# Attention values in groups of 8 and 4 heads, reciprocals turned through a projection bank, heads turned in pairs

## What was changed

Self-attention values are multiplied in groups of 8 heads, cross-attention values in groups of 4, in odd steps; two heads' scores and the previous two heads' transposes stand together in even steps. An output bank is used whole (512 columns). The reciprocals of 16 or 4 heads are spread by GpSimd, turned in four transposes into a projection bank as a unit of the table (`n1`, `m0` to `m3`), copied out by ScalarE, and VectorE multiplies 512 columns at once. `probs` has 4 slots for 2 and `probsT` 12 for 6. The table of units is reordered, the layer norms have two input buffers for one, and GpSimd's other operations are placed by step.

```diff
-    (0, "q0", -1), (1, "k0", -1), (2, "q1", -1), (3, "k1", -1), (7, "o2", -2), (8, "v0", -1),
-    (9, "v1", -1), (10, "q2", -1), (11, "xT", 1), (12, "k2", -1), (13, "qq", 1), (14, "q3", -1),
-    (15, "xqT", -2), (16, "kk", 1), (17, "ffn", -2), (18, "v2", -1), (19, "vv", 1), (20, "v3", -1),
-    (21, "k3", -1), (22, "ctxT", 0), (23, "o1", 0), (29, "x1T", 0),
+    (0, "q0", -1), (1, "q1", -1), (3, "m3", -2), (4, "k2", -1), (8, "o2", -2), (9, "xT", 1), (11, "q2", -1),
+    (12, "qq", 1), (13, "q3", -1), (14, "kk", 1), (15, "k3", -1), (16, "v2", -1), (17, "xqT", -2), (19, "n1", 0),
+    (19, "vv", 1), (20, "v3", -1), (21, "ffn", -2), (21, "ctxT", 0), (23, "o1", 0), (24, "m0", -1), (24, "k0", 0),
+    (25, "k1", 0), (27, "m1", -1), (27, "v0", 0), (28, "v1", 0), (29, "x1T", 0), (30, "m2", -1),
 ]
 
-EARLY = ("k0", "v0", "k1", "v1", "k2", "v2", "k3", "v3")
-EARLY_STEP = 24
-MIDDLE_STEPS = (16, 19)
-O2_STEPS = (4, 5, 6, 7)
+GROUP_TURNED = {"n1": 8, "m0": 16, "m1": 20, "m2": 24, "m3": -4}
+EARLY = ("k2", "v2", "k3", "v3")
+EARLY_STEP = 26
+MIDDLE_STEPS = (14, 16)
+O2_STEPS = (5, 6, 7, 8)
 LOOP_FROM, LOOP_TO = 3, NB - 1
-OUT_USES = 2 + H // 2
+OUT_USES = 1 + H // 4
+HEAD_SLOTS, COPY_SLOTS = 4, 12
...
+def group_of(t):
+    size = 8 if t % STEPS < H else 4
+    return t - t % size, t - t % size + size
...
+    return t % COPY_SLOTS if t < 24 else t % 8
...
-    return (t // 8 if t < H else (t - H) // 2) % 2
+    return 0 if t < H else (1 + (t - H) // 4) % 2
...
-        probs = sb("probs", [P, 2, SC])
-        probsT = sb("probsT", [P, 6, SC])
+        probs = sb("probs", [P, HEAD_SLOTS, SC])
+        probsT = sb("probsT", [P, COPY_SLOTS, SC])
...
+            def spread(i, first):
+                heads = 16 if first % STEPS < H else 4
+                use, _, _ = out_use(i, first)
+                o = out_parity(first)
+                wait_alone(pool, recip_h_ready, use + 1)
+                if not isinstance(use, int) or use > 1:
+                    wait_alone(pool, out_taken, use if heads == 16 else use - 1)
+                nc.gpsimd.tensor_copy(
+                    recip[:, o].rearrange("p (a d) -> p a d", a=2 * heads),
+                    recip_h[:, o, 0:2 * heads].unsqueeze(2).to_broadcast([P, 2 * heads, H * H // heads]),
+                ).then_inc(recip_ready, 1)
...
+                elif what in GROUP_TURNED:
+                    act.wait_ge(full, before + 1)
+                    nc.scalar.copy(recip[:, out_parity(GROUP_TURNED[what])], pb[:]).then_inc(taken, 1)
...
-                        wait(act, turned, n - 1)
+                        wait(act, turned, n - 3)
...
-                    if head := head_of(i, t - 2):
-                        use, _, last = out_use(i, t - 2)
-                        if last:
-                            heads, o = 8 if head[0] == 1 else 2, out_parity(t - 2)
-                            act.wait_ge(recip_h_ready, use + 1)
-                            wait(act, out_taken, use - 1)
-                            nc.scalar.copy(
-                                recip[:, o].rearrange("p q (h d) -> p q h d", h=heads),
-                                recip_h[:, o, :, 0:heads].unsqueeze(3).to_broadcast([P, QT, heads, P // heads]),
-                            ).then_inc(recip_ready, 1)
-                    if head_of(i, t - 4):
-                        use, _, last = out_use(i, t - 4)
-                        if last:
-                            act.wait_ge(out_full, use + 1)
-                            o = out_parity(t - 4)
-                            nc.scalar.copy(recipT[:, o], out_bank[o][:, T:2 * T]).then_inc(recipT_ready, 1)
...
+            def invert(i, first, size):
+                kind, _, h, n = head_of(i, first)
+                use, _, last = out_use(i, first)
+                wait_alone(dve, probs_ready, n + size)
+                of = sums[:, kind - 1, h:h + size]
+                if kind == 1:
+                    dst = recip_h[:, out_parity(first), 2 * h:2 * (h + size)]
+                    done = nc.vector.reciprocal(dst.rearrange("p (q j e) -> p q j e", q=QT, e=2),
+                                                of.rearrange("p (e j) q -> p q j e", e=2))
+                else:
+                    dst = recip_h[:, out_parity(first), 0:2 * size]
+                    done = nc.vector.reciprocal(dst.rearrange("p (j q e) -> p j q e", q=QT, e=2),
+                                                of.rearrange("p (j e) q -> p j q e", e=2))
+                if last:
+                    done.then_inc(recip_h_ready, 1)
+            def divide_values(i, what):
+                first = GROUP_TURNED[what]
+                o = out_parity(first)
+                wait_taken(dve, i, what)
+                p = (first % STEPS - H) // 2
+                dst = y1T[:] if what == "n1" else y2T[:, p:p + 2]
+                halves = [a.rearrange("p (k t) -> p k t", k=2) for a in (out_bank[o][:], recip[:, o])]
+                nc.vector.tensor_tensor(dst, *halves, ALU.mult).then_inc(out_taken, 1)
+            def copy_turned(i, t, n):
+                dve.wait_ge(turned, n + 1)
+                wait(dve, pv_done, slot_free(i, t))
+                nc.vector.tensor_copy(probsT[:, copy_slot(t)], probsT_bank[t % 2][:, 0:SC]).then_inc(turned_copied, 1)
...
+                    if t % 2 == 0:
+                        for u in (t, t + 1):
+                            if head := head_of(i, u):
+                                masked_max(u, head)
+                        for u in (t - 2, t - 1):
+                            if head := head_of(i, u):
+                                copy_turned(i, u, head[3])
+                        first, end = group_of(t - 1)
+                        if end == t and head_of(i, first):
+                            invert(i, first, end - first)
+                    for what in units_at(i, t - 1):
+                        if what in GROUP_TURNED:
+                            divide_values(i, what)
...
+                    pe.wait_ge(recip_ready, out_use(i, first)[0] + 1)
+                    for c in range(2 * QT):
+                        done = nc.tensor.transpose(pb[:, c * P:(c + 1) * P],
+                                                   recip[:, out_parity(first), c * P:(c + 1) * P], ident[:])
...
             def times_v(i, t):
@@ -971,56 +1013,45 @@
                 kind, b, h, n = head_of(i, t)
                 use, first, _ = out_use(i, t)
                 ob = out_bank[out_parity(t)]
-                size = 4 if kind == 1 else 2
+                size = 8 if kind == 1 else 4
                 pe.wait_ge(turned_copied, n + size)
                 if first:
-                    wait(pe, out_taken, use - 1)
+                    wait(pe, out_taken, use if kind == 1 else use - 1)
 
                 if kind == 1 and h == 0:
                     wait_taken(pe, i, "vv", back=1)
                 if kind == 2 and h % 8 == 0:
-                    wait_taken(pe, i, f"v{h // 4}")
-                    wait_taken(pe, i, f"v{h // 4 + 1}")
-                for kt, (lo, plo, phi) in enumerate(((0, 0, T), (P, T, SC))):
-                    for g in range(h, h + size):
+                    for m in (0, 1):
+                        wait_taken(pe, i, f"v{h // 4 + m}", back=1 if h < 8 else 0)
+                step = 8 if kind == 1 else 2
+                for g0, kt in [(g0, kt) for g0 in range(h, h + size, step) for kt in range(2)]:
+                    lo, plo, phi = ((0, 0, T), (P, T, SC))[kt]
+                    for g in range(g0, g0 + step):
                         if kind == 1:
 
                             j, e = g % 4, g % 8 // 4
-                            r, m, opens, closes = 32 * j, 32, e == 0, e == 1
+                            r, m, opens, closes, col = 32 * j, 32, e == 0, e == 1, g // 8 * T
                             v = v1[:, kt, g // 8 * 4 + j, 32 * e:32 * e + 32]
                         else:
-                            r, m, opens, closes = D2 * (g % 2), D2, True, True
+                            r, m, opens, closes, col = D2 * (g % 2), D2, True, True, g % 4 // 2 * T
                             v = v2[:, kt, g * D2:(g + 1) * D2]
-                        done = nc.tensor.matmul(ob[r:r + m, lo:T], v, probsT[:, copy_slot(t + g - h), plo:phi],
+                        done = nc.tensor.matmul(ob[r:r + m, col + lo:col + T], v, probsT[:, copy_slot(t + g - h), plo:phi],
                                                 start=opens and kt == 0, stop=closes and kt == 1,
                                                 skip_group_check=True)
                 done.then_inc(pv_done, size)
 
-            def turn_recip(i, t):
-                use, _, last = out_use(i, t)
-                if last:
-                    pe.wait_ge(recip_ready, use + 1)
-                    ob = out_bank[out_parity(t)]
-                    for q in range(QT):
-                        done = nc.tensor.transpose(ob[:, T + q * P:T + (q + 1) * P], recip[:, out_parity(t), q],
```

(172 more changed lines are left out.)

53 lines of the change are left out of this document (25 added, 28 removed).

## What the kernel has to compute

```python
x = layernorm(x + self_attention(x))            # 16 heads of 16 channels, causal; q and k rotated by an angle per head
x = layernorm(x + cross_attention(x, ctx))      # 16 heads of 64 channels, causal, linear position bias
x = layernorm(x + ffn(x))                       # one linear layer on int8-quantised rows
# each attention: softmax(q @ k.T * scale + mask) @ v for each head, heads joined, one output projection
```

## Baseline

| what | value |
|---|---|
| median of 3 runs (lowest to highest) | 1201.58 us (1199.75 to 1201.69) |
| the profiled execution's own time, its span | 1198.16 us, 1196.1 us |
| mean granted TensorE clock, as a share of full speed | 0.983 |
| TensorE matmuls busy (share of the span) | 1099.9 us (92%) |
| VectorE, ScalarE, GpSimd busy | 844.4 us (71%), 826.4 us (69%), 189.9 us (16%) |
| chain that ended last, by engine | TensorE 69%, VectorE 15%, issue 9%, DMA 3% |

### Profiler output for the unedited kernel

One profiled execution on the slowest core, in us unless ns is written; L12 is line 12 of the kernel. 1 busy time (PEld: TensorE's weight loads), 2 busy tenths in 40 slices (PEclk: granted clock), 3 DMA queues, 4 the chain that ended last, 5 costly groups with the idle time before them and its releaser, 6 DMA issues.

```text
span 1196.1 us, 30394 instructions
## 1 busy us (share of the span) xinstructions
PE 1099.9 (92%) x8920; PEld 866.4 (72%) x8920; DVE 844.4 (71%) x3450; ACT 826.4 (69%) x2952; POOL 189.9 (16%) x214
## 2 busy tenths in 40 slices
PE   3578999999999999999999999999999999999984
PEld 3467687877868687786868778686877778786763
DVE  4636767677867767777776778777677777768564
ACT  3557777687766768676776867677686767776561
POOL 2020112020211202021120202112020211201011
PEclk9798999999999999999999999999999999999997
DMA  8560706034070703406070340707034070700000
GB/s 262 64 84 14 98 2 86 22 50 59 13 93 0 88 18 49 58 13 93 0 95 11 49 58 13 93 0 96 10 50 57 13 93 0 89 9 10 2 9 10
DMA packets 95445, 57.94 MB, mean 48 GB/s; under 512 B 5872, under 2 KB 94192, under 8 KB 95344
## 3 DMA queue, kind: packets, MB, share of 16 engines
q1 hardware_dynamic: 94912, 56.92, 32.1%
q10 hardware_dynamic: 432, 0.01, 0.0%
HBM read 40.13 MB, written 16.78 MB: 48 GB/s over the span
## 4 chain that ended last, share of the span: by engine, by line
PE 69%; DVE 15%; issue 9%; DMA 3%; ACT 1%; SPq 1%; DVEq 1%; POOL 0%; POOLq 0%
PE proj_bank L835 13%; PE probsT_bank L964 10%; PE score_bank L954 10%; PE proj_bank L927 9%; PE proj_bank L843 9%; PE out_bank L994 8%; DVE masked L722 5%; PE out_bank L1006 3%; PE proj_bank L850 3%; PE score_bank L940 3%; DVE probsT L732 3%; DMA k_st<-parts_dram 2%; DVE neg_max L722 2%; PE proj_bank L827 1%; DVE ln_s L639 1%
## 5 line engine op out<-in xcount | busy, mean ns | idle before, releaser
L554 ACT ACTIVATE probs<-masked,neg_max 128x128 f32<-128x128 f32 (+1 forms) x1024 | 458.8, 451 | 273.3 <-DVE neg_max L722 254.6
L732 DVE COPY probsT<-probsT_bank 128x384 f32<-128x384 f32 x512 | 283.2, 553 | 25.2 <-issue 16.6
L964 PE MATMUL probsT_bank<-ident,probs 128*128 128x128 f32 x1536 | 252.7, 280 | 10.9 <-ACT probs L554 6.6
L722 DVE CUSTOM_DVE_ANT_0 masked<-score_bank,mask 128x128 f32<-128x128 f32 (+1 forms) x512 | 160.8, 352 | 123.4 <-PE score_bank L940 120.4
L722 DVE CUSTOM_DVE_ANT_0 masked<-score_bank,alibi 128x128 f32<-128x128 f32 (+1 forms) x512 | 161.1, 352 | 113.7 <-PE score_bank L954 111.2
L964 PEld LDWEIGHTS probsT_bank<-ident,probs 128*128 128x128 f32 x1536 | 175.7, 142 | 64.4 <-issue 39.7
L554 ACT ACTIVATION_READ_ACCUMULATOR probs<-masked,neg_max 128x1 f32 x1024 | 194.5, 190 | 0.0
L994 PE MATMUL out_bank<-probsT,v 128*32 128x256 f32 (+3 forms) x2048 | 166.5, 335 | 0.7 <-DVE probsT L732 0.7
L954 PE MATMUL score_bank<-k,q 64*128 64x128 f32 (+1 forms) x1024 | 118.5, 349 | 26.2 <-DVE neg_max L722 24.0
L994 PEld LDWEIGHTS out_bank<-probsT,v 128*32 128x32 f32 (+1 forms) x2048 | 88.8, 122 | 62.5 <-issue 29.3
L927 PE MATMUL proj_bank<-wo_s,y2T 128*128 128x256 f32 x512 | 121.5, 382 | 0.0
(11 more groups left out here) (111 smaller groups left out, 2003.7 us busy)
## 6 DMA issues: line engine op xcount, KB each, us to landing
parts_dram<-parts SPq DMA_DIRECT2D x32, 384.0 KB, 3.3
q_st<-parts_dram SPq DMA_DIRECT2D x96, 128.0 KB, 5.6
k_st<-parts_dram SPq DMA_DIRECT2D x96, 128.0 KB, 9.8
x_in<-in_x SPq DMA_DIRECT2D x16, 256.0 KB, 4.3
c_in<-in_ctx SPq DMA_DIRECT2D x16, 256.0 KB, 4.4
out<-y_out SPq DMA_DIRECT2D x16, 256.0 KB, 10.8
k<-in_wk SPq DMA_DIRECT2D x1, 1024.0 KB, 9.2
v<-in_wv SPq DMA_DIRECT2D x1, 1024.0 KB, 11.3
```

The lines of the kernel that those rows point to most:

```text
L554: done = nc.scalar.activation(probs[:, t % 2, lo:hi], masked[:, t % 2, lo:hi], ACT.Exp, bias=neg_max[:, t % 2, q:q + 1], scale=-1.0, accum ...
L722: done = nc.vector.tensor_tensor_reduce(out=masked[:, t % 2, lo:hi], in0=score_bank[t % 2][:, lo:hi], in1=(mask1 if kind == 1 else alibi[: ...
L732: nc.vector.tensor_copy(probsT[:, copy_slot(t - 2)], probsT_bank[t % 2][:, 0:SC]).then_inc(turned_copied, 1)
L964: done = nc.tensor.transpose(probsT_bank[s][:, c * P:(c + 1) * P], probs[:, s, c * P:(c + 1) * P], ident[:])
```

## A guess before measuring

TensorE was taken to set the pace, busy 67.44 of a turn's 69.77 us. Per turn 1.5 + 0.9 + 1.5 - 1.2 = 2.7 us saved, about 43 over 16 turns, gave 1158 us, range 1122 to 1192.

## Measured

The kernel now needs 6.6% more time.

The changed kernel takes 1280.25 us (median of 4 runs, 1276.45 to 1281.55) against 1200.71 us before: a ratio of 1.0657, 95% interval 1.063 to 1.0684. It is 79.5 us slower, about 5 us for each of the 16 sequences.

The account below looks back on a forecast made before the run.

Parts of the forecast that it names:

- The bound: In one loop turn of the kernel before, TensorE sets the pace: busy 67.44 of 69.77 us.
- The two terms of saved work: TensorE per turn: ten pairs of reciprocal transposes become five fours, 1.5 us less; six fewer value-product groups, 0.9 us less.
- The recovered idle time: Key and value projections move into the cross-attention stretch where TensorE idles; 1.5 of its 1.89 us recovered per turn.
- the allowance for new waits: Value products one step behind their copies: 0.3 us of TensorE wait at four of six groups, 1.2 us a turn.
- the forecast's gain: Per turn, before new waits: 1.5 us from reciprocals, 0.9 from value groups, 1.5 from idle time; 3.9 us.
- The strongest way to slower: VectorE, also holding layer norms and divisions, copies late: 1.5 us wait at six groups, about 1283 us; slower 0.10.
- the table that crowds ScalarE: A reason given for the slower case: the table puts qq, q3, kk and k3 on ScalarE in four steps on end.

## Review

### Why the prediction was wrong

The forecast was 1158 us, faster; the changed kernel took 1280.25 us against 1200.71.

**The bound was right for the kernel before.** TensorE sets the pace there: it was busy for 67.44 of the 69.77 us of a turn. In the changed kernel it no longer did: of the 800 us between 300 and 1100 us it was idle for 25.5 before and for 82.4 after. With the value products and the second head's transposes of each pair one step later than the change has them it was idle for 17.2.

**The two terms of saved work came out, the sum of TensorE's work less so.** The forecast was 1.5 us a turn from the reciprocals and 0.9 from the value groups. By the prices in the chain of waits, ten pairs of reciprocal transposes at 0.37 us became five fours at 0.44, which is 1.5 us; four cross-attention heads take 1.45 us where two groups of two took 0.80 each, and eight self-attention heads 1.44 where two groups of four took 0.79 each, which is 4 x 0.15 + 2 x 0.14 = 0.9 us. But with those two moves made, TensorE's busy time in a turn fell only from 67.44 to 65.82 us, 1.6. At least part of the difference is in the transposes of the probabilities, which were busy for 16.55 us of that turn against 15.62 before; the forecast had no term for them.

**The recovered idle time was too large.** 1.5 us a turn was forecast. With the two moves made, TensorE's idle time was 1.43 us a turn where it had been 2.33, which is 0.9.

**The step that failed is the allowance for new waits, 1.2 us a turn.** It set 2.5 us of VectorE's work on two heads against 2.2 us of TensorE's in the same step, took the difference of 0.3 us as the wait at four groups of value products, and had no wait anywhere else. In one turn of the changed kernel the waits at value products alone were 4.67 us. The main cause of the slowdown is that the new order puts two consumers directly behind their producers, on a TensorE that follows a fixed order: value products behind the copies of the last two heads, and the second head's transposes behind that head's exponential. With both one step later, and grouping, reciprocals and table of units left as the change has them, the kernel took 1154.9 us: 125 us less than the changed kernel and 44 below the kernel before. With the values alone one step later it took 1221.7. That 1154.9 us lies close to the forecast 1158 is partly luck: without the waits the forecast's gain is 3.9 us a turn, and measured were 2.5.

The pieces that the allowance missed, in one turn of the changed kernel:
- Two of the four waits at value products, 0.58 and 0.48 us, are not far from the 0.3 us allowed. At the third, 0.83 us, four other operations of VectorE (2.5 us) stood in front of the maxima. Nor can VectorE get ahead: it waits for scores that TensorE issues only behind the value products (2.61 us behind this group), so the two engines take turns.
- The largest, 2.78 us, stands at the first steps of the loop's body, where VectorE pauses 2.29 us. With the loop written out the pause disappears and the changed kernel gains 55 us, the kernel before only 17. The kernel before had such a pause too, 1.68 us, but TensorE met it with other work in hand and waited at most 0.6 us. The Trainium skill ("Runtime: NRT & Kernel Launch", section on instruction fetch mechanics) says that a taken branch to code outside the fetch window stalls for the fetch of the target; the run with the loop written out agrees that the pause comes with the loop, and no run here separates the fetch from the rest of the branch.
- After that wait the granted clock was 0.50 in this turn: value products of 2.83 us and a projection of 1.79, where at the next edge, with the clock at 1.00, the same two took 1.52 and 1.59: 1.5 us. The low clock followed at 6 of 11 edges.
- Transposes of a pair's second head waited for ScalarE's exponential: 25.7 us between 300 and 1100 us of the changed kernel, 2.3 us in this turn, and 37.2 us between 300 and 1100 us when the values alone came later. The forecast had no term for pairing the heads; it counted the six transposes only as time in which VectorE works.

**The strongest way to slower named the right wait, and its time agrees partly by luck.** It said that VectorE comes late to the copies, 1283 us, and gave this a chance of one in ten. Its 9.0 us a turn were 1.5 us at each of six groups; in the turn above 4.67 us at four groups, 1.5 of the clock and 2.3 at the transposes make 8.5. Of its reasons, the layer norms show at the wait of 0.83 us; the pause behind the largest wait was not among them, and the table that crowds ScalarE was still the same when the waits went. What would have raised its chance was in the trace before: VectorE's pause at the start of each body, 1.68 us in the turn shown, directly in front of a copy.

### What to carry to other kernels

Regrouping work to save a bottleneck engine's time also changes its distance from what it waits for: check, for each consumer that moves, that a full step of other work lies between producer and consumer on an engine that follows a fixed order, and count the producer's whole queue, not its own duration. Where a kernel runs in a hardware loop, look at what stands in the first steps of the body, since an engine that pauses there can stall whoever consumes from it next: VectorE's pause was there in the kernel before, in the changed kernel and in the fastest one with a loop, and TensorE waited for it at most 0.6, 3.0 and 1.2 us. If a regrouping comes out slower, put more distance between producers and consumers before it is dropped: here the same grouping went from 1280.25 to 1154.9 us.

### What the runs showed of the hardware

- Writing the loop's 12 turns out made every kernel faster that it was applied to: 17 us for the kernel before (1182.3 us), 55 us for the changed kernel (1225.2), 22 us for the one with values and second heads one step later (1132.5 against 1154.9). VectorE's pause at the start of the body, 1.68 us before and 2.29 in the changed kernel in the turns shown, went with the loop.
- TensorE's granted clock fell to 0.50 after an idle stretch of 2.78 us in an otherwise packed turn, and stayed at 1.00 after one of 2.80 us a turn later. In the changed kernel it fell at 6 of 11 edges between 300 and 1100 us, all with 2.6 to 3.0 us of idle time, so the length of the idle stretch alone does not decide it; what does is open here.
- It also fell, to 0.52, behind 3.30 us in which TensorE was busy for 1.84 us and its longest single wait was 1.0 us. With values and second heads one step later, where the longest wait between 300 and 1100 us was 1.2 us, it stayed at 1.00 throughout.
